# A graph kernel's first twelve microseconds: c's spread in place of idle products, none between A^T's quarters, and the first quarter of the first aggregation unscaled in single precision

## The chip, the cores and the metric

The kernel runs on one Trainium2 chip with all 8 of its cores. Each core computes two of the 16 batches at the end, but all 16 in the first stage, since its batch norms need the statistics of the whole batch; no core talks to another. The metric is the device time in microseconds of the slowest of the 8 cores. The median of three runs of the kernel before is 165.9 us.

## The reference, cut to what matters

Only the first layer is touched by the change, and of it the aggregation of the first batch. `n` is 512, `d` is 128, `features` has 16 batches.

```python
A_norm = A + jnp.eye(n, dtype=A.dtype)
deg = jnp.sum(A_norm, axis=0) + jnp.sum(A_norm, axis=1) - jnp.diagonal(A_norm)
dinv = jax.lax.rsqrt(deg)
A_hat = A_norm * dinv[:, None] * dinv[None, :]
agg = jnp.einsum('nm,bmd->bnd', A_hat, features)
x = agg.reshape(-1, d)
h = jax.nn.relu(_batchnorm(x @ W1.T + b1, g1, be1))
out = _batchnorm(h @ W2.T + b2, g2, be2)
```

A layer norm follows, then a second layer of eight Euler steps `h + dt * f(h)`, which the kernel computes as a polynomial in two matrices. Its matrices are prepared early: R is the powers of `w * d_clamped @ w.T`, and c is a column of `sigmoid(alpha) * dt / 2` that scales the adjacency matrix.

## The kernel before, in words

Almost every large product is made of three passes in a reduced format (fp32r): each operand is split into a high and a low part, and high times high, high times low and low times high are added in one bank. A product in full single precision (f32) is the other way to do it; the profile shows it as two records of one instruction.

The adjacency matrix comes transposed in four quarters of 128 rows, A_T[0] to A_T[3], one DMA each on SP's queue. Each engine runs its own written list, and semaphores tie the lists together. The head of the kernel goes so:

- **TensorE** runs seven idle products (zeros times zeros of 512 columns, `wake_clock`), the first power of R, two idle products, the second power, two idle products. Then for each quarter it waits for the DMA and transposes the quarter with four transposes of 128 columns (`transposed`, L1196); behind quarter 0 comes R's third step, behind quarter 1 two idle products, behind quarter 2 one. Then R's last step (512 columns in f32), c's spread (four transposes that turn a column of values into a row, `spread`, L1096), the first product of G (`g_mul(0)`, L1171, 512 columns in f32), and, once dinv is known, dinv's spread. After that come 24 products of the first two batches (`aggregate_first_two`, L1107), and then, in turn, `hidden(b - 1)` (six products at L1076) and `aggregate(b)` (twelve at L1141, L1142, L1145) for every batch.
- **VectorE** copies R's powers out (L754), sums the rows of each transposed quarter (L770), adds up the degrees (L778), takes the reciprocal (L781), scales quarter 0 by dinv into Ah_hi[0] (L783), and makes the four low parts Ah_lo (L787). Then it makes X_lo of batch 1 (L793) and scales the first finished aggregation (`agg_scale`, L811).
- **ScalarE** sums the columns of each quarter (L501), makes X_hi of batch 0, takes the square root of the degrees, and scales quarters 1 to 3 by dinv into Ah_hi (L507).
- **GpSimd** adds the identity to each quarter's diagonal block (L386), and makes X_lo of batch 0 (L384) between the third and the fourth of these additions.

The product of batch 0 with quarter k takes 128 columns of X as the stationary operand and Ah[k], 512 columns, as the moving one; Ah[k] is A_T[k] with each row (partition) scaled by that row's dinv. The second scaling, by column, is done by `agg_scale` on the result.

Of the kernel before, what the change touches and what calls it, by code (L numbers as in the profile page):

```python
# [24 lines left out]
P = 128  # L25
# [20 lines left out]
def gnn_core(nc, x, adj_t, adj, vectors, weights, out):  # L46
# [12 lines left out]
    with ExitStack() as ctx:  # L59
# [98 lines left out]
        wTd = at("wTd", 83, [P, D])  # L158
        f_32 = at("f_32", 83.5, [P, D])

        idle_left, idle_right = (nc.const_aps.tensor(0.0, (P, n), F32).bitcast(F32R) for n in (P, N))

        f_hi = at("f_hi", 84.5, [P, D], F32R)
# [24 lines left out]
        def sem(name):  # L188
# [13 lines left out]

        A_tr, colsum_ready, eye_added, deg_ready, sd_ready, dinv_ready = (sem(n) for n in (
            "A_tr", "colsum_ready", "eye_added", "deg_ready", "sd_ready", "dinv_ready"))
        Ah0_hi_ready, Ah_hi_ready, Ah_ready, dinv_row_mm, dinv_row_ready = (sem(n) for n in (
            "Ah0_hi_ready", "Ah_hi_ready", "Ah_ready", "dinv_row_mm", "dinv_row_ready"))
# [120 lines left out]

        F_FROM, PN_FROM, PT_FROM = 4, 4, 5


        G_SHARES = {7: 6, 8: 6, 9: 6, 10: 6, 11: 6, 12: 3, 13: 3}
        G_ADDS = {8: (0,), 9: (1,), 10: (2,), 11: (3,), 12: (4, 5), 13: (6, 7)}

        @block.sync
        def _(sp):
            sp.dma_start(vec[:], vectors).then_inc(vec_in, 16)
            for t in range(T):
                sp.dma_start(A_T[:, t], adj_t[t]).then_inc(adj_t_in[t], 16)
            sp.dma_start(x_tile(0), x[0]).then_inc(x_arrived(0)[0], 16)

            sp.wait_ge(adj_t_in[T - 1], 16)
            sp.dma_start(x_tile(1), x[1]).then_inc(x_arrived(1)[0], 16)
            sp.dma_start(raw[:], weights).then_inc(weights_in, 16)
            for b in range(2, RING):
                sp.dma_start(x_tile(b), x[b]).then_inc(x_arrived(b)[0], 16)
            sp.dma_start(A_n[:], adj).then_inc(adj_in, 16)
            for b in range(RING, B):
                if b == RING:

                    sp.wait_ge(X0_split, 1)  # L350
                elif b == RING + 1:
# [12 lines left out]
            sp.dma_start(out[:, T - 1, 0], y_out[:, T - 1, 0]).then_inc(out_sent, 16)  # L364
            sp.wait_ge(out_sent, 16 * (T + 1))

        @block.gpsimd
        def _(pool):
# [9 lines left out]
            for t in range(T):  # L378

                diag = A_T[:, t, t * P:(t + 1) * P]  # L380
                pool.wait_ge(colsum_ready, t + 1)
                pool.wait_ge(A_tr, t + 1)
                if t == T - 1:
                    pool.tensor_tensor(X_lo[:, 0], x_tile(0), X_hi[:, 0].bitcast(F32), ALU.subtract).wait_op(  # L384
                        X0_hi_ready, 1, GE).then_inc(X0_split, 1)
                pool.tensor_tensor(diag, diag, ident[:], ALU.add).then_inc(eye_added, 1)  # L386

            def x_low(b):
                pool.tensor_tensor(X_lo[:, b % 2], x_tile(b), X_hi[:, b % 2].bitcast(F32), ALU.subtract).wait_op(  # L389
# [84 lines left out]
        def _(act):  # L474
# [28 lines left out]
            act.activation(sd, deg, ACT.Sqrt).wait_op(deg_ready, 1, GE).then_inc(sd_ready, 1)  # L503

            act.wait_ge(dinv_ready, 1)
            for t in range(1, T):
                act.activation(Ah_hi[:, t], A_T[:, t], ACT.Copy, scale=dinv[:, t:t + 1]).wait_op(  # L507
                    eye_added, t + 1, GE).then_inc(Ah_hi_ready, 1)
            x_high(1)
# [219 lines left out]
        def _(dve):  # L729
# [45 lines left out]
            for part in range(1, T):  # L775
# [3 lines left out]
                dve_link, n, GE).then_inc(deg_ready, 1)  # L779

            dve.reciprocal(dinv, sd).wait_op(sd_ready, 1, GE).then_inc(dinv_ready, 1)  # L781
            dve.wait_ge(eye_added, 1)
            dve.tensor_scalar(Ah_hi[:, 0], A_T[:, 0], dinv[:, 0:1], None, ALU.mult).wait_op(  # L783
                dinv_ready, 1, GE).then_inc(Ah0_hi_ready, 1)

            def ah_low(t):
                dve.scalar_tensor_tensor(out=Ah_lo[:, t], in0=A_T[:, t], scalar=dinv[:, t:t + 1],  # L787
                                         in1=Ah_hi[:, t].bitcast(F32), op0=ALU.mult, op1=ALU.subtract).wait_op(
                                             *(Ah_hi_ready, t) if t else (Ah0_hi_ready, 1), GE).then_inc(Ah_ready, 1)

            for t in range(T):
# [276 lines left out]
        def _(pe):  # L1068
# [35 lines left out]
            def aggregate_first_two():  # L1104

                def product(b, k, left, right, *wait, start=False, stop=False):
                    done = pe.matmul(bank[b], left[:, b, k * D:(k + 1) * D], right[:, k], start=start, stop=stop)  # L1107
                    return done.wait_op(*wait, GE) if wait else done

                pe.wait_ge(X0_hi_ready, 1)  # L1110
                product(0, 0, X_hi, Ah_hi, Ah0_hi_ready, 1, start=True)
                product(0, 1, X_hi, Ah_hi, Ah_hi_ready, 1)
                product(0, 0, X_lo, Ah_hi, X0_split, 1)
                product(0, 1, X_lo, Ah_hi)
                product(0, 2, X_hi, Ah_hi, Ah_hi_ready, 2)
                product(0, 2, X_lo, Ah_hi)
                product(0, 0, X_hi, Ah_lo, Ah_ready, 1)
                product(0, 3, X_hi, Ah_hi, Ah_hi_ready, 3)
                product(0, 3, X_lo, Ah_hi)
                product(0, 1, X_hi, Ah_lo, Ah_ready, 2)  # L1120
                product(0, 2, X_hi, Ah_lo, Ah_ready, 3)
                product(1, 0, X_hi, Ah_hi, X_hi_ready, 1, start=True)
                product(1, 1, X_hi, Ah_hi)
                product(0, 3, X_hi, Ah_lo, Ah_ready, 4, stop=True).then_inc(agg_done, 1)
                product(1, 2, X_hi, Ah_hi)
                product(1, 3, X_hi, Ah_hi)
                for k in range(T):
                    product(1, k, X_hi, Ah_lo)
# [69 lines left out]

            wake_clock(7)
            r_power(0)  # L1200
            wake_clock(2)
            r_power(1)
            wake_clock(2)
            pe.wait_ge(id_ready, 1)
            for t in range(T):
                pe.wait_ge(adj_t_in[t], 16)
                transposed(bank[A_TR_BANKS[t]], A_T[:, t])
                if t == 0:
                    r_power(2)
                elif t < T - 1:  # L1210
                    wake_clock(T - 1 - t)
            r_power(3)
            pe.wait_ge(c_ready, 1)
            spread(bank[3], c_n).then_inc(c_row_mm, 1)
            g_mul(0)
            pe.wait_ge(dinv_ready, 1)
            spread(bank[5], dinv).then_inc(dinv_row_mm, 1)
# [230 lines left out]
```

## Time and profile before

| what | value |
|---|---|
| median of 3 runs | 165.9 us (165.82 to 166.12) |
| the profiled execution | 165.93 us |
| its span on core 1, the slowest | 164.3 us |
| spans of the 8 cores | 163.5 to 164.3 us |
| TensorE busy | 97% of the span |
| VectorE, ScalarE, GpSimd busy | 68%, 65%, 42% |

The span runs from the first to the last instruction of a core. The profiled execution took 1.6 us more than the span of its slowest core, which lies around the program.

### The profile page before, as it was taken

Reading aid. Unit: us, or ns where it says so; the run is one execution under the profiler, and the core shown is the slowest. Engines: PE = TensorE matmul, PEld = TensorE weight load, DVE = VectorE, ACT = ScalarE, POOL = GpSimd, SP = SyncE. Lnnn points to the kernel's source line nnn. Section 1 sums busy time; section 2 is a strip of 40 time slices with the busy share of each in tenths; the row PEclk is TensorE's granted clock in tenths of the full one; section 3 lists DMA queues with packets and bytes.
Section 4 is the critical chain, followed back from the end, with each engine's and each line's share of the span. In section 5 each row is a group of like instructions: output and inputs, shape, how many; then the busy total and the mean of one; then the engine's idle time right before and its main releaser. Section 6 shows DMA issues by size and latency. Waiting matters only on the chain.

```text
span 164.3 us, 2445 instructions; the slowest of 8 cores (163.5 to 164.3 us)
## 1 busy us (share of the span) xinstructions
PE 159.5 (97%) x802; PEld 130.5 (79%) x802; DVE 111.6 (68%) x225; ACT 107.2 (65%) x231; POOL 68.4 (42%) x69
## 2 busy tenths in 40 slices
PE   7999999999999999999999999999999999999990
PEld 6878888888888888888676655678789889999990
DVE  2289689986759668989999999889982133120343
ACT  5569799999788888656599999905761123200241
POOL 5160699969999998977700000231220000000000
PEclk9999999999999999999999999999999999999999
DMA  3779624120306000000000000000000000000003
GB/s 56 251 178 283 225 64 131 66 64 25 102 16 181 2 0 0 0 6 0 0 0 0 0 0 0 4 2 0 0 0 4 0 0 0 4 0 0 0 24 108
DMA packets 4044, 7.38 MB, mean 45 GB/s; under 512 B 448, under 2 KB 1216, under 8 KB 3904
## 3 DMA queue, kind: packets, MB, share of 16 engines
q1 hardware_dynamic: 3888, 7.15, 15.3%
q8 instruction: 7, 0.11, 0.3%
q10 hardware_dynamic: 144, 0.07, 0.1%
q14 instruction: 5, 0.04, 0.1%
HBM read 6.69 MB, written 0.52 MB: 44 GB/s over the span
## 4 chain that ended last, share of the span: by engine, by line
PE 97%; DVE 1%; ACT 0%; issue 0%
PE banks L1076 50%; PE banks L1141 8%; PE banks L1142 8%; PE banks L1145 8%; PE banks L1258 6%; PE banks L1102 3%; PE banks L1107 3%; PE banks L1267 2%; PE banks L1304 1%; PE banks L1196 1%; PE banks L1306 1%; PE banks L1310 1%; PE banks L1090 1%; PE banks L1158 1%; PE banks L1283 1%; PE banks L1096 1%
## 5 line engine op out<-in xcount | busy, mean ns | idle before, releaser
L1141 PE MATMUL banks<-Ah_hi,X_hi 128*128 128x512 f32 x56 | 21.8, 390 | 0.0
L1142 PE MATMUL banks<-Ah_lo,X_hi 128*128 128x512 f32 x56 | 21.8, 390 | 0.0
L815 DVE TENSOR_TENSOR ag_lo<-ag,ag_hi 128x512 fp32r<-128x512 f32 x15 | 17.6, 1175 | 4.6 <-ACT ag_hi L526 3.6
L389 POOL TENSOR_TENSOR X_lo<-X_ring,X_hi 128x512 fp32r<-128x512 f32 x12 | 17.8, 1484 | 6.4 <-DVE ag_lo L815 6.3
L819 DVE BATCH_NORM_STATS2 st<-zT 128x6 f32<-128x512 f32 x28 | 19.1, 682 | 0.2 <-ACT zT L533 0.2
L627 ACT ACTIVATE zT<-zT,small 128x1024 f32<-128x1024 f32 (+1 forms) x18 | 18.5, 1086 | 0.4 <-DVE small L881 0.4
L533 ACT ACTIVATE zT<-banks 128x512 f32<-128x512 f32 x32 | 17.5, 594 | 0.6 <-DVE st L829 0.5
L811 DVE TENSOR_TENSOR ag<-banks,dinv_row 128x512 f32<-128x512 f32 x16 | 11.0, 687 | 7.1 <-PE banks L1145 6.5
L1036 DVE TENSOR_TENSOR V_lo<-banks,V_hi 128x256 fp32r<-128x256 f32 x12 | 4.7, 423 | 15.6 <-ACT V_hi L701 15.6
L1145 PE MATMUL banks<-Ah_hi,X_lo 128*128 128x512 f32 x56 | 15.0, 389 | 0.0
L701 ACT ACTIVATE V_hi<-banks 128x256 fp32r<-128x256 f32 x12 | 4.4, 384 | 16.1 <-PE banks L1076 16.1
L411 POOL TENSOR_TENSOR G<-G,g_tmp 128x384 f32<-128x384 f32 (+3 forms) x15 | 13.1, 894 | 1.8 <-ACT g_tmp L557 1.3
L1076 PE MATMUL banks<-V_hi,P_hi 128*128 128x256 f32 x48 | 13.6, 283 | 0.0
L1076 PE MATMUL banks<-V_hi,P_lo 128*128 128x256 f32 x48 | 13.6, 283 | 0.0
L1076 PE MATMUL banks<-V_lo,P_hi 128*128 128x256 f32 x48 | 13.6, 283 | 0.0
L1145 PEld LDWEIGHTS banks<-Ah_hi,X_lo 128*128 128x128 f32 x56 | 10.5, 188 | 2.2
L1141 PEld LDWEIGHTS banks<-Ah_hi,X_hi 128*128 128x128 f32 x56 | 10.5, 188 | 2.1
L1142 PEld LDWEIGHTS banks<-Ah_lo,X_hi 128*128 128x128 f32 x56 | 10.5, 188 | 2.1
L887 DVE BATCH_NORM_STATS2 st<-banks 128x6 f32<-128x512 f32 x16 | 11.1, 692 | 1.2 <-PE banks L1076 1.2
L1076 PE MATMUL banks<-ag_hi,W_hi 128*128 128x512 f32 x30 | 11.7, 389 | 0.0
L1076 PE MATMUL banks<-ag_hi,W_lo 128*128 128x512 f32 x30 | 11.7, 389 | 0.0
L1076 PE MATMUL banks<-ag_lo,W_hi 128*128 128x512 f32 x30 | 11.7, 389 | 0.0
(216 smaller groups left out, 428.1 us busy)
## 6 DMA issues: line engine op xcount, KB each, us to landing
X_ring<-x SPq DMA_DIRECT2D x14, 256.0 KB, 3.0
A_T<-adj_t SPq DMA_DIRECT2D x4, 256.0 KB, 5.4
A_n<-adj SPq DMA_DIRECT2D x1, 1024.0 KB, 8.1
X_own<-x SPq DMA_DIRECT2D x2, 256.0 KB, 4.1
out<-y_out SPq DMA_DIRECT2D x3, 128.0 KB, 1.8
raw<-weights SPq DMA_DIRECT2D x1, 320.0 KB, 4.4
vec<-vectors SPq DMA_DIRECT2D x1, 73.5 KB, 1.9
out<-y_out SPq DMA_DIRECT2D x1, 64.0 KB, 1.6
```

The source lines that it names most:

```text
L389: pool.tensor_tensor(X_lo[:, b % 2], x_tile(b), X_hi[:, b % 2].bitcast(F32), ALU.subtract).wait_op(X_hi_ready, b, GE).then_inc(X_split, 1)
L411: added = pool.tensor_tensor(G_32[:, slots], G_32[:, slots], g_tmp[:, m % 2, slots], ALU.add)
L533: act.activation(zT[:, f, b], z_bank(b, f), ACT.Copy).wait_op(z_done, FH * b + f + 1, GE).then_inc(z_stored, 1)
L627: act.activation(z, z, ACT.Relu, bias=t1[:, f:f + 1], scale=s1[:, f:f + 1]).then_inc(h_ready, 1)
L811: dve.tensor_tensor(ag_32[:, b % 2], bank[b % 2], dinv_row[:], ALU.mult).wait_op(agg_done, b + 1, GE).then_inc(ag32_ready, 1)
L815: dve.tensor_tensor(ag_lo[:, b % 2], ag_32[:, b % 2], ag_hi[:, b % 2].bitcast(F32), ALU.subtract).wait_op(ag_hi_ready, b + 1, GE).then_inc ...
L819: return dve.bn_stats(st1[:, f, b], zT[:, f, b]).wait_op(z_stored, FH * b + f + 1, GE)
L887: dve.bn_stats(st2[:, 2 * j + e], o_bank(j, e)).wait_op(o_done, 2 * j + e + 1, GE).then_inc(o_read, 1)
L1076: done = pe.matmul(dst, w, m, start=begin, stop=end, skip_group_check=shared)
L1141: pe.matmul(bank[b % 2], X_hi[:, b % 2, k], Ah_hi[:, t], start=t == 0, stop=False)
L1142: pe.matmul(bank[b % 2], X_hi[:, b % 2, k], Ah_lo[:, t], start=False, stop=False)
L1145: last = pe.matmul(bank[b % 2], X_lo[:, b % 2, t * D:(t + 1) * D], Ah_hi[:, t], start=False, stop=t == T - 1)
```

## The change

Four edits, all in the head:

- behind R's first power the two idle products go, and c's spread (with its waits for c and the identity) stands there; it goes from its old place behind R's last step. Behind R's second power one idle product stays of two;
- between the transposes of A^T's quarters the three idle products go;
- quarter 0 of batch 0's aggregation is no longer three passes of X (high, low) times Ah[0] (high, low). VectorE scales the 128 columns of X by dinv (`x0_scaled`), and one f32 product of them with the unscaled A_T[0] goes into the same bank. `RAW` is the number of quarters done in this way;
- since Ah[0] is then not needed first, ScalarE makes Ah_hi in the order 1, 3, 0 and VectorE makes Ah_hi[2] and the low parts in the order 1, 2, 3, 0. GpSimd makes X_lo of batch 0 for the other three quarters alone, after all four diagonal additions.

```diff
+        RAW = 1
+        AH_HI_ORDER, AH_LO_ORDER = (1, 3, 0), (1, 2, 3, 0)
...
-                if t == T - 1:
-                    pool.tensor_tensor(X_lo[:, 0], x_tile(0), X_hi[:, 0].bitcast(F32), ALU.subtract).wait_op(
-                        X0_hi_ready, 1, GE).then_inc(X0_split, 1)
                 pool.tensor_tensor(diag, diag, ident[:], ALU.add).then_inc(eye_added, 1)
+            pool.tensor_tensor(X_lo[:, 0, RAW * D:], x_tile(0)[:, RAW * D:], X_hi[:, 0, RAW * D:].bitcast(F32),
+                               ALU.subtract).wait_op(X0_hi_ready, 1, GE).then_inc(X0_split, 1)
...
-            for t in range(1, T):
+            for t in AH_HI_ORDER:
                 act.activation(Ah_hi[:, t], A_T[:, t], ACT.Copy, scale=dinv[:, t:t + 1]).wait_op(
...
-            dve.wait_ge(eye_added, 1)
-            dve.tensor_scalar(Ah_hi[:, 0], A_T[:, 0], dinv[:, 0:1], None, ALU.mult).wait_op(
-                dinv_ready, 1, GE).then_inc(Ah0_hi_ready, 1)
+            for t in range(RAW):
+                dve.tensor_scalar(x0_scaled[:, t], x_tile(0)[:, t * D:(t + 1) * D], dinv[:, t:t + 1], None,
+                                  ALU.mult).wait_op(dinv_ready, 1, GE).then_inc(x0_scaled_ready, 1)
+            dve.tensor_scalar(Ah_hi[:, 2], A_T[:, 2], dinv[:, 2:3], None, ALU.mult).wait_op(
+                eye_added, 3, GE).then_inc(Ah2_hi_ready, 1)
...
+                for k in range(RAW):
+                    pe.matmul(bank[0], x0_scaled[:, k], A_T[:, k], start=k == 0, stop=False).wait_op(
+                        x0_scaled_ready, k + 1, GE)
...
             r_power(0)
-            wake_clock(2)
+            pe.wait_ge(c_ready, 1)
+            pe.wait_ge(id_ready, 1)
+            spread(bank[3], c_n).then_inc(c_row_mm, 1)
             r_power(1)
-            wake_clock(2)
-            pe.wait_ge(id_ready, 1)
+            wake_clock(1)
             for t in range(T):
                 pe.wait_ge(adj_t_in[t], 16)
                 transposed(bank[A_TR_BANKS[t]], A_T[:, t])
                 if t == 0:
                     r_power(2)
-                elif t < T - 1:
-                    wake_clock(T - 1 - t)
             r_power(3)
-            pe.wait_ge(c_ready, 1)
-            spread(bank[3], c_n).then_inc(c_row_mm, 1)
             g_mul(0)
```

TensorE's list before, from the first power of R to dinv's spread. L1085 and L1090 are R's steps, L1102 is an idle product, L1196 transposes a quarter, L1096 is a spread (the first c's, the second dinv's), L1171 is `g_mul(0)`:

```order
L1085 MATMUL banks<-vec,wTd 128x128
L1102 MATMUL banks<-const-float32-0.0 128x512 x2
L1090 MATMUL banks<-R_pow 128x128
L1102 MATMUL banks<-const-float32-0.0 128x512 x2
L1196 MATMUL banks<-ident,A_T 128x128 x4
L1090 MATMUL banks<-R_pow 128x256
L1196 MATMUL banks<-ident,A_T 128x128 x4
L1102 MATMUL banks<-const-float32-0.0 128x512 x2
...
L1090 MATMUL banks<-R_pow 128x512
L1096 MATMUL banks<-ident,small 128x128 x4
L1171 MATMUL banks<-R_pow 128x512
L1096 MATMUL banks<-ident,small 128x128 x4
```

The same stretch of TensorE's list in the changed program, and the first rows of the aggregation behind it (L1112 is a spread, L1213 a quarter's transposes, L1188 `g_mul(0)`, L1128 the new f32 product, L1123 the products in three passes):

```order
L1101 MATMUL banks<-vec,wTd 128x128
L1112 MATMUL banks<-ident,small 128x128 x4
L1106 MATMUL banks<-R_pow 128x128
L1118 MATMUL banks<-const-float32-0.0 128x512
L1213 MATMUL banks<-ident,A_T 128x128 x4
L1106 MATMUL banks<-R_pow 128x256
L1213 MATMUL banks<-ident,A_T 128x128 x12
L1106 MATMUL banks<-R_pow 128x512
L1188 MATMUL banks<-R_pow 128x512
L1112 MATMUL banks<-ident,small 128x128 x4
L1128 MATMUL banks<-A_T,x_scaled 128x512
L1123 MATMUL banks<-Ah_hi,X_hi 128x512
```

Five idle products fewer stand between R's first step and the last quarter, twelve transposes now stand in a row, and c's spread has moved from behind R's last step to behind its first.

VectorE's list in the changed program, from the reciprocal (L794) to the first `agg_scale` (L827). Before, it had the same rows without L797, and L799 worked on quarter 0:

```order
L794 RECIPROCAL small<-small 128x4
L797 TENSOR_SCALAR x_scaled<-X_ring,small 128x128
L799 TENSOR_SCALAR Ah_hi<-A_T,small 128x512
L803 SCALAR_TENSOR_TENSOR Ah_lo<-A_T,small,Ah_hi 128x512 x4
L809 TENSOR_TENSOR X_lo<-X_ring,X_hi 128x512
L827 TENSOR_TENSOR ag_81<-banks,dinv_row 128x512
```

One instruction of 128 columns has come in ahead of the five long ones and of everything that follows them.

## Rows read from the trace of the kernel before

**Rows 1.** The page: the span, and TensorE's busy time and share.

```profile
span 164.3 us, 2445 instructions; the slowest of 8 cores (163.5 to 164.3 us)
PE 159.5 (97%) x802; PEld 130.5 (79%) x802; DVE 111.6 (68%) x225; ACT 107.2 (65%) x231; POOL 68.4 (42%) x69
```

**Rows 2.** Cores: us from first to last instruction, mean granted clock.

```profile
core 1: 164.3 us, clock 1.000
core 4: 164.0 us, clock 1.000
```

**Rows 3.** Chain that ended last, core 1: start us, us, what (head).

```profile
1.10 3.32 PE banks L1102 x7
...
4.85 0.85 PE banks L1102 x2
...
6.13 0.85 PE banks L1102 x2
6.98 0.60 PE banks L1196 x4
7.58 0.43 PE banks L1090 x2
...
8.45 0.44 PE banks L1102 x2
...
9.55 0.44 PE banks L1196 x4
9.98 0.86 PE banks L1090 x2
10.84 0.44 PE banks L1096 x4
11.28 0.86 PE banks L1171 x2
12.14 0.44 PE banks L1096 x4
12.58 5.48 PE banks L1107 x24
18.06 1.36 PE banks L1076 x6
```

**Rows 4.** Timeline, core 1: start, busy us, engine, line, what, [idle before].

```profile
3.34 0.28 DVE L743 TENSOR_SCALAR wTd<-vec,small 128x128 f32<-128x128 f32 x1
...
8.56 2.15 DVE L770 TENSOR_REDUCE small<-banks 128x4 f32<-128x512 f32 x3
...
10.13 1.27 POOL L384 TENSOR_TENSOR X_lo<-X_ring,X_hi 128x512 fp32r<-128x512 f32 x1 [0.20 <-PE banks L1196]
...
11.22 0.18 DVE L781 RECIPROCAL small<-small 128x4 f32<-128x4 f32 x1 [0.27 <-ACT small L503]
...
11.43 0.66 DVE L783 TENSOR_SCALAR Ah_hi<-A_T,small 128x512 fp32r<-128x512 f32 x1
...
11.49 1.95 ACT L507 ACTIVATE Ah_hi<-A_T,small 128x512 fp32r<-128x512 f32 x3 [0.30 <-DVE small L781]
...
12.13 2.74 DVE L787 SCALAR_TENSOR_TENSOR Ah_lo<-A_T,small,Ah_hi 128x512 fp32r<-128x512 f32 x4
...
15.83 0.69 DVE L811 TENSOR_TENSOR ag<-banks,dinv_row 128x512 f32<-128x512 f32 x1 [0.36 <-PE banks L1107]
...
16.56 0.63 ACT L526 ACTIVATE ag_hi<-ag 128x512 fp32r<-128x512 f32 x1
```

**Rows 5.** Chain that ended last, core 2.

```profile
4.49 0.44 PE banks L1102 x2
```

**Rows 6.** Chain that ended last, core 4.

```profile
2.43 5.45 DMA A_T<-adj_t
...
8.94 0.63 PE banks L1196 x4
...
17.64 1.36 PE banks L1076 x6
```

More of the change, by code:

```diff
@@ L159, in gnn_core @@
         f_32 = at("f_32", 83.5, [P, D])
+        x0_scaled = at("x0_scaled", 72, [P, 1, D])
         idle_left, idle_right = (nc.const_aps.tensor(0.0, (P, n), F32).bitcast(F32R) for n in (P, N))
@@ L204, in gnn_core @@
             "A_tr", "colsum_ready", "eye_added", "deg_ready", "sd_ready", "dinv_ready"))
-        Ah0_hi_ready, Ah_hi_ready, Ah_ready, dinv_row_mm, dinv_row_ready = (sem(n) for n in (
-            "Ah0_hi_ready", "Ah_hi_ready", "Ah_ready", "dinv_row_mm", "dinv_row_ready"))
+        Ah2_hi_ready, Ah_hi_ready, Ah_ready, dinv_row_mm, dinv_row_ready = (sem(n) for n in (
+            "Ah2_hi_ready", "Ah_hi_ready", "Ah_ready", "dinv_row_mm", "dinv_row_ready"))
+        x0_scaled_ready = sem("x0_scaled_ready")
         al_ready, c_ready, c_row_mm, c_row_ready = (sem(n) for n in (
@@ L328, in gnn_core, with ah_high, ah_low_ready @@
         F_FROM, PN_FROM, PT_FROM = 4, 4, 5
+        RAW = 1
+        AH_HI_ORDER, AH_LO_ORDER = (1, 3, 0), (1, 2, 3, 0)
+        def ah_high(t):
+            return (Ah2_hi_ready, 1) if t == 2 else (Ah_hi_ready, AH_HI_ORDER.index(t) + 1)
+        def ah_low_ready(t):
+            return Ah_ready, AH_LO_ORDER.index(t) + 1
         G_SHARES = {7: 6, 8: 6, 9: 6, 10: 6, 11: 6, 12: 3, 13: 3}
@@ L350, in _ @@
                     sp.wait_ge(X0_split, 1)
+                    sp.wait_ge(x0_scaled_ready, 1)
                 elif b == RING + 1:
@@ L781, in _ @@
             dve.reciprocal(dinv, sd).wait_op(sd_ready, 1, GE).then_inc(dinv_ready, 1)
[L782 to L784 removed]
+            dve.wait_ge(x_arrived(0)[0], 16)
+            for t in range(RAW):
[3 more added lines that the diff above has]
+                eye_added, 3, GE).then_inc(Ah2_hi_ready, 1)
             def ah_low(t):
@@ L788, in ah_low @@
                                          in1=Ah_hi[:, t].bitcast(F32), op0=ALU.mult, op1=ALU.subtract).wait_op(
-                                             *(Ah_hi_ready, t) if t else (Ah0_hi_ready, 1), GE).then_inc(Ah_ready, 1)
-            for t in range(T):
+                                             *ah_high(t), GE).then_inc(Ah_ready, 1)
+            for t in AH_LO_ORDER:
                 ah_low(t)
@@ L1108, in product @@
                     return done.wait_op(*wait, GE) if wait else done
+                pe.wait_ge(eye_added, RAW)
+                for k in range(RAW):
+                    pe.matmul(bank[0], x0_scaled[:, k], A_T[:, k], start=k == 0, stop=False).wait_op(
+                        x0_scaled_ready, k + 1, GE)
                 pe.wait_ge(X0_hi_ready, 1)
[L1111 to L1115, printed above, removed]
+                product(0, 1, X_hi, Ah_hi, *ah_high(1))
+                product(0, 1, X_lo, Ah_hi, X0_split, 1)
+                product(0, 2, X_hi, Ah_hi, *ah_high(2))
                 product(0, 2, X_lo, Ah_hi)
-                product(0, 0, X_hi, Ah_lo, Ah_ready, 1)
-                product(0, 3, X_hi, Ah_hi, Ah_hi_ready, 3)
+                product(0, 1, X_hi, Ah_lo, *ah_low_ready(1))
+                product(0, 3, X_hi, Ah_hi, *ah_high(3))
                 product(0, 3, X_lo, Ah_hi)
[L1120 to L1124, printed above, removed]
+                product(0, 2, X_hi, Ah_lo, *ah_low_ready(2))
+                product(1, 1, X_hi, Ah_hi, X_hi_ready, 1, start=True)
                 product(1, 2, X_hi, Ah_hi)
+                product(0, 3, X_hi, Ah_lo, *ah_low_ready(3), stop=True).then_inc(agg_done, 1)
                 product(1, 3, X_hi, Ah_hi)
-                for k in range(T):
-                    product(1, k, X_hi, Ah_lo)
+                product(1, 0, X_hi, Ah_hi, *ah_high(0))
+                for k in AH_LO_ORDER:
+                    product(1, k, X_hi, Ah_lo, *ah_low_ready(k))
                 product(1, 0, X_lo, Ah_hi, X1_split, 1)
```

## The prediction

> **What bounds the kernel now.** I read the page first. TensorE is busy for 159.5 us of a span of 164.3 us [rows 1], so every other engine only matters where TensorE waits for it, and a change in the head is worth what it moves the start of TensorE's dense stream. The list of cores comes second: the spans lie between 163.5 and 164.3 us [rows 1], core 1 is the last with 164.3 and core 4 has 164.0 [rows 2]. The metric is the last core, so the head has to be read on it, and on one other kind of core.
>
> Third, the chain that ended last on core 1 [rows 3]. It never leaves TensorE: idle products, R's steps, transposes, spreads, the 24 products of the first two batches (5.48 us), and `hidden(0)` at 18.06 us. From there to the end of the span it is 164.3 - 18.06 = 146.24 us. On core 4 the same step stands at 17.64 us [rows 6], and 164.0 - 17.64 = 146.36 us. So a core's span is the start of `hidden(0)` plus some 146.3 us, whatever happened earlier: a gain in the head is kept in full to the end. That is the first thing to see.
>
> The second is TensorE's clock. The records' own granted clock says 1.000 throughout [rows 2], but durations tell its level in the head. Two idle products take 0.85 us on core 1 at 4.85 and at 6.13 us [rows 3], and the same two take 0.44 us on core 2 at 4.49 us [rows 5] and on core 1 at 8.45 us [rows 3]. The first is the lower level (1.2 GHz), the second the upper (2.4 GHz). On core 2 the clock had risen before 4.49 us, on core 1 it rose inside quarter 0's transposes: they took 0.60 us, where four transposes at the upper level take 0.44 (9.55 us) and would take 0.88 at the lower. With t at the lower level, t + (0.44 - t/2) = 0.60, so t = 0.32 and the rise was at 6.98 + 0.32 = 7.30 us. What core 1 did before it rose was idle products, R's steps, and at most one or two transposes. The core with the late rise is the slowest core.
>
> **The change part by part, on core 1.**
>
> *c's spread for two idle products.* The place is 4.85 to 5.70 us, at the lower level. Four transposes there cost 2 x 0.44 = 0.88 us against 0.85: nothing. Its old place behind R's last step, 0.44 us at 10.84 [rows 3], is freed.
>
> *One idle product fewer behind R's second power.* At 6.13 us one of the two goes, 0.43 us. Quarter 0's transposes start at 6.56 instead of 6.98. If the clock still rises at 7.30, 0.74 us at the lower level does 0.37 of 0.44, the rest takes 0.07, and they end at 7.37 instead of 7.58 us: 0.21 earlier.
>
> *No idle products between the quarters.* 0.44 at 8.45 us and one of 0.22 go from TensorE. VectorE's three last row sums took 2.15 us for three from 8.56 [rows 4], with no idle time: VectorE, not TensorE, is late there, so the degree sum follows quarter 0 and comes 0.21 earlier, no more. The reciprocal starts at 11.22 - 0.21 = 11.01 and dinv is there at 11.19 us. The cover of this edit is the arrival of the quarters: on core 4 the last quarter's transposes started at 8.94 us at its arrival [rows 6], and there nothing is gained in dinv.
>
> *TensorE until dinv.* From 7.37: 0.43 for R's third step, 3 x 0.44 for three quarters, 0.86 for R's last step, 0.86 for `g_mul(0)` [rows 3]: 7.37 + 3.47 = 10.84 us. It then waits for dinv until 11.19, a wait that before did not exist (`g_mul(0)` ended at 12.14, dinv was there at 11.40). Four transposes that start out of a wait took 0.63 us on core 4 against 0.44 [rows 3, 6]. With 0.07 us for the semaphore, an estimate from the 0.09 us between the reciprocal's end (11.40) and ScalarE's start (11.49) [rows 4], dinv's spread ends at 11.26 + 0.63 = 11.89 us.
>
> *The f32 product.* 512 columns in f32 took 0.86 us at L1171 [rows 3]; three fp32r products take 3 x 5.48/24 = 0.68 us. So it costs 0.18 us more than it replaces. What it needs: dinv, then VectorE's 0.28 us (the same form at L743, [rows 4]), so 11.22 + 0.28 = 11.50 us, before 11.89. It ends at 12.75 us. The first product in three passes needs Ah_hi[1] from ScalarE, a third of 1.95 us [rows 4] after 11.28, so 11.93 us; Ah_hi[2] from VectorE comes at 11.43 + 0.66 = 12.09 and a little; X_lo of batch 0, 1.27 us on GpSimd for 512 columns at 10.13 [rows 4], is now 384 columns and one diagonal addition later, and is ready at about 11 us. All three are ready before 12.75.
>
> *The stream.* 21 products of 0.228 us are left: 12.75 + 4.79 = 17.54 us for `hidden(0)`, against 18.06. The gain on core 1 is 0.52 us. On core 4, where the arrival holds the quarters, it is the freed 0.44 less the 0.18, 0.26 us: its span becomes 163.74, core 1's 163.78 us. So they meet, and the slowest core is 0.52 us earlier.
>
> *Where a new wait could stand.* VectorE has the 0.28 us more ahead of its long operations, about 0.21 where it overlaps, as much as it starts earlier. It would be ready for the first `agg_scale` at 15.83 - 0.36 = 15.47 us as before [rows 4], while its product is finished at 12.75 + 11 x 0.228 = 15.26: `agg_scale` no longer waits for TensorE, and starts some 0.33 us earlier than before where TensorE is 0.52 earlier. ag_hi was ready at 16.56 + 0.63 = 17.19 [rows 4]; now at 16.86, and `hidden(0)` is due at 17.54. The slack of 0.68 us holds. Ah_lo in its new order (2.74 us for four) is ready quarter by quarter from about 12.6 + 0.7 us on, ahead of its products.
>
> The sum is made against the profiled execution's own 165.93 us, which agrees with the median of 165.9: 165.93 - 0.52 = 165.4 us. Bounds of the unknown parts: if dinv's spread costs 0.44 even out of a wait, 0.19 more is gained (165.2); if the last core is one of core 4's kind, the gain is 0.26 (165.67).
>
> **The rivals.**
>
> *The clock does not rise at its old time (slower).* Between 4.85 us and 7.30 us core 1 had idle products and R's steps almost alone [rows 3]. In the changed list more than half of that stretch is transposes: 0.88 us of the spread and 0.74 of quarter 0. No core here shows a rise behind a stretch of transposes, for or against. If transposes do nothing to raise the clock, a late core goes on at the lower level: quarter 0 ends at 6.56 + 0.88 = 7.44, then 0.86, 3 x 0.88, 1.72 to 12.66, `g_mul(0)` to 14.38, the spread to 15.26, the f32 product to 16.98 us against 12.75, 4.2 us later. If the two long f32 products bring it up halfway, at 13 us, the same end is 13 + 0.69 + 0.44 + 0.86 = 14.99, 2.2 us later. So 167.6 to 169.6 us, say 168.6. It decides as soon as one of 8 cores misses its rise by over 2 us, as each later microsecond costs half of one. A weaker form, a rise later by one or two us on one core, gives 166.0 to 166.5 us.
>
> The Trainium skill, "TensorE: Matmul & The Clock Gate", Part 4, says that for a transpose the full clock "doesn't engage", as it does not count as the engine being busy in the same way. No row here shows that, and by that rule the time would be this rival's. The rows that bear on it show only that transposes run at the upper level once it is there (0.44 us for four at 9.55 us).
>
> *The arrival of the quarters decides (no change).* Core 4 waited for a quarter whose DMA took 5.45 us [rows 6]. If the slowest core is such a one, for instance because its data come still later, 0.26 us is left: 165.67 us.
>
> *The gain is eaten at the first hand-over (no change).* If VectorE's operations come 0.7 us later than worked out, `hidden(0)` waits and the gain shrinks to nothing, 165.7 to 165.9 us. For it speaks that `agg_scale` loses its 0.36 us of reserve; against it the 0.68 us that ag_hi keeps.
>
> **How the numbers follow.** The forecast, 165.4 us, has 0.58; the clock's outright failure 0.17; its weaker form 0.07; the arrival 0.12; the hand-over 0.06. I give the clock under a quarter: zeros times zeros raise it too, so it is not the numbers' own activity that is looked for, and the transposes keep the array as occupied as the idle products do. The forecast's own range is 165.15 to 165.65. For 8 in 10 the range goes from 165.1 to 167.0: it takes in all but the outright failure and small ends of the rest. A difference of 0.2% (0.33 us) is about what a measurement of this kernel can tell from none. Most of the forecast lies below 165.57; faster gets 0.55, within 0.2% 0.22 (both no-change rivals and the forecast's upper end), slower 0.23.
>
> **What would show it.** In the chain of the slowest core after: no spread between R's last step and `g_mul(0)`; dinv's spread out of a short wait at 11.2 to 11.3 us; the f32 product in 0.86 us; `hidden(0)` at 17.5 us; and 146.3 us from there to the end. Transposes of quarters 1 to 3 in 0.44 us each on all cores mean that the clock rose; 0.88 us each on any core means the first rival. A wait of TensorE ahead of `hidden(0)` means the hand-over. The prediction is wrong if any core is at the lower level beyond 7.5 us, if the f32 product costs more than 0.86 us, or if the 146.3 us grow.

## The result, and the profile after

The changed kernel takes 165.5 us (median of 17 runs, 165.07 to 166.18) against 165.83 us before (17 runs beside them, 165.46 to 166.12). The ratio is 0.9979, with a 95% interval of 0.9973 to 0.9986: 0.35 us or 0.21% faster. The forecast was 165.4 us. In some executions the cores of one die run at a lower granted clock (187 to 188 us here); ratios and mean spans leave these out, medians do not.

The page of the profile after, same lines as [rows 1]; this execution took 165.5 us:

```profile
span 163.8 us, 2434 instructions; the slowest of 8 cores (163.0 to 163.8 us)
PE 158.1 (97%) x795; PEld 128.2 (78%) x795; DVE 111.1 (68%) x226; ACT 107.0 (65%) x231; POOL 68.6 (42%) x69
```

The cores, as in [rows 2] (us from the first to the last instruction, mean granted clock):

```profile
core 1: 163.3 us, clock 1.000
core 2: 163.8 us, clock 1.000
```

Core 1, the slowest before at 164.3 us, is now at 163.3. The slowest is core 2. To see why, first the chain that ended last on core 1, which answers to [rows 3] (start us, us, what; L1101 and L1106 are R's steps, L1112 a spread, L1118 an idle product, L1213 a quarter's transposes, L1128 the f32 product, L1123 the three-pass products, L1092 `hidden`):

```profile
4.85 0.85 PE banks L1112 x4
5.70 0.43 PE banks L1106 x2
6.13 0.43 PE banks L1118
6.56 0.63 PE banks L1213 x4
...
7.21 0.46 DVE small L783
...
8.23 0.76 DVE small L783 x2
8.99 0.35 issue
9.34 0.69 DVE small L783
...
10.85 0.62 PE banks L1112 x4
11.48 0.86 PE banks L1128 x2
12.34 4.79 PE banks L1123 x21
17.12 1.36 PE banks L1092 x6
```

Up to the start of quarter 0 the head is as worked out: the spread takes the 0.85 us of the two idle products, and quarter 0's transposes start at 6.56. (Between R's first step and the last quarter six idle products have gone, two, one and three; the text ahead of the prediction says five.) The clock again rises inside quarter 0's transposes, but earlier than worked out: they take 0.63 us, so by the prediction's own formula the rise is at 6.94 us, not 7.30, and they end at 7.19 instead of 7.37. Then the chain leaves TensorE for VectorE's row sums, which it did not do before. `hidden(0)` starts at 17.12 us, 0.94 earlier than in [rows 3], where 0.52 was forecast.

The timeline of core 1 after, as in [rows 4] (start, busy us, engine, line, what, idle before it and what ended it):

```profile
8.15 1.88 DVE L783 TENSOR_REDUCE small<-banks 128x4 f32<-128x512 f32 x3
...
10.53 0.18 DVE L794 RECIPROCAL small<-small 128x4 f32<-128x4 f32 x1 [0.27 <-ACT small L516]
...
10.85 0.62 PE L1112 MATMUL banks<-ident,small 128*128 128x128 f32 x4 [0.22 <-DVE small L794]
...
14.89 0.69 DVE L827 TENSOR_TENSOR ag<-banks,dinv_row 128x512 f32<-128x512 f32 x1
15.62 0.63 ACT L539 ACTIVATE ag_hi<-ag 128x512 fp32r<-128x512 f32 x1
```

The three row sums start at 8.15 instead of 8.56 us and take 1.88 us where they took 2.15 [rows 4], and the reciprocal starts at 10.53 instead of 11.22: 0.69 us earlier, not 0.21. The new wait of TensorE for dinv is there, 0.22 us. VectorE's first `agg_scale` has no idle time before it, as forecast, and ag_hi is ready at 16.25, 0.87 ahead of `hidden(0)`.

Now core 2 after, the slowest, its chain:

```profile
1.97 5.45 DMA A_T<-adj_t
...
7.55 0.63 PE banks L1213 x4
...
8.25 0.63 PE banks L1213 x4
...
8.90 0.63 PE banks L1213 x4
9.53 0.86 PE banks L1106 x2
10.39 0.86 PE banks L1188 x2
11.25 0.46 PE banks L1112 x4
11.71 0.86 PE banks L1128 x2
12.57 4.80 PE banks L1123 x21
17.37 1.53 PE banks L1092 x6
```

Here the transfer of quarter 1 (5.45 us from its issue at 1.97) holds TensorE until 7.55 us, and each later quarter is taken out of a wait, in 0.63 us. After the last quarter the two long f32 steps and the spread follow without a gap. This is the kind of core 4 before [rows 6]. The DMA of a quarter stands in the chain of five of the 8 cores now; before it stood in the chain of two. `hidden` takes 1.53 us for its six products against 1.36, a first hand-over that is late by 0.17 us. The timeline of core 2 shows why: ScalarE stood idle for the weights' DMA, and what it does for the first batch came behind.

```profile
14.46 0.42 ACT L524 ACTIVATE W_hi<-raw 128x256 fp32r<-128x256 f32 x1 [0.47 <-DMA raw<-weights]
...
16.95 0.69 DVE L831 TENSOR_TENSOR ag_lo<-ag,ag_hi 128x512 fp32r<-128x512 f32 x1 [0.79 <-ACT ag_hi L539]
...
17.70 0.50 PE L1092 MATMUL banks<-ag_lo,W_hi 128*128 128x512 f32 x1
```

ag_lo is finished at 17.64 us, and the third product of `hidden(0)` starts behind it, at 17.70. On core 1 `hidden` takes 1.36 us, with no such wait.

### The profile page after: what moved, and what is told of

It is laid out like the page before. It is cut to its first block, busy times and chain, and to the rows that moved or that the text cites. A ratio compares the mean times of both kernels' runs of the same rounds, so it can differ in the third digit from the quotient of the medians.

```text
span 163.8 us, 2434 instructions; the slowest of 8 cores (163.0 to 163.8 us)
## 1 busy us (share of the span) xinstructions
PE 158.1 (97%) x795; PEld 128.2 (78%) x795; DVE 111.1 (68%) x226; ACT 107.0 (65%) x231; POOL 68.6 (42%) x69
## 4 chain that ended last, share of the span: by engine, by line
PE 93%; DMA 3%; DVE 1%; SPq 0%; issue 0%; ACT 0%
PE banks L1092 50%; PE banks L1158 8%; PE banks L1159 8%; PE banks L1162 8%; PE banks L1272 6%; DMA A_T<-adj_t 3%; PE banks L1123 3%; PE banks L1281 2%; PE banks L1318 1%; PE banks L1213 1%; PE banks L1320 1%; PE banks L1324 1%; PE banks L1175 1%; PE banks L1297 1%; PE banks L1312 1%; PE banks L1106 1%
## 5 line engine op out<-in xcount | busy, mean ns | idle before, releaser
L402 POOL TENSOR_TENSOR X_lo<-X_ring,X_hi 128x512 fp32r<-128x512 f32 x12 | 18.3, 1528 | 6.8 <-DVE ag_lo L831 6.6
L831 DVE TENSOR_TENSOR ag_lo<-ag,ag_hi 128x512 fp32r<-128x512 f32 x15 | 16.9, 1126 | 4.7 <-ACT ag_hi L539 3.5
L827 DVE TENSOR_TENSOR ag<-banks,dinv_row 128x512 f32<-128x512 f32 x16 | 11.0, 686 | 6.5 <-PE banks L1162 6.5
L1092 PE MATMUL banks<-V_hi,P_hi 128*128 128x256 f32 x48 | 13.6, 283 | 0.0
L1092 PE MATMUL banks<-V_hi,P_lo 128*128 128x256 f32 x48 | 13.6, 283 | 0.0
L1092 PE MATMUL banks<-V_lo,P_hi 128*128 128x256 f32 x48 | 13.6, 283 | 0.0
L903 DVE BATCH_NORM_STATS2 st<-banks 128x6 f32<-128x512 f32 x16 | 11.1, 693 | 1.3 <-PE banks L1092 1.3
L1092 PE MATMUL banks<-ag_lo,W_hi 128*128 128x512 f32 x30 | 11.8, 393 | 0.0
L1092 PE MATMUL banks<-ag_hi,W_hi 128*128 128x512 f32 x30 | 11.7, 389 | 0.0
L1092 PE MATMUL banks<-ag_hi,W_lo 128*128 128x512 f32 x30 | 11.7, 389 | 0.0
## 6 DMA issues: line engine op xcount, KB each, us to landing
vec<-vectors SPq DMA_DIRECT2D x1, 73.5 KB, 1.9
```

What stands on the lines that cost most here:

```text
L827: dve.tensor_tensor(ag_32[:, b % 2], bank[b % 2], dinv_row[:], ALU.mult).wait_op(agg_done, b + 1, GE).then_inc(ag32_ready, 1)
L831: dve.tensor_tensor(ag_lo[:, b % 2], ag_32[:, b % 2], ag_hi[:, b % 2].bitcast(F32), ALU.subtract).wait_op(ag_hi_ready, b + 1, GE).then_inc ...
L903: dve.bn_stats(st2[:, 2 * j + e], o_bank(j, e)).wait_op(o_done, 2 * j + e + 1, GE).then_inc(o_read, 1)
L1092: done = pe.matmul(dst, w, m, start=begin, stop=end, skip_group_check=shared)
```

## The experiments

Theory A: what the change gives comes from TensorE's list of the head, above all from the idle products that stood between the quarters and kept the last quarter's transposes, and so dinv, back; after it the arrival of the quarters is the bound on the slowest core. Theory B: it comes from starting the aggregation with a product that needs no scaled A. Beside these stood the question that the prediction left open, whether transposes raise the clock. All kernels ran beside runs of the kernel before on the same chip. With each ratio stands the mean span over all cores, less that of the kernel before beside it. It tells small steps apart better than the slowest core does: by the scatter of the runs it is good to 0.05 to 0.08 us (0.3 for the two kernels of over 167 us).

| kernel | median us | before us | ratio, 95% interval | mean span, us against before |
|---|---|---|---|---|
| product only | 166.05 | 165.85 | 1.0010 (1.0000 to 1.0021) | +0.18 |
| lists only | 165.48 | 165.85 | 0.9988 (0.9969 to 1.0007) | -0.28 |
| gaps only | 165.56 | 165.85 | 0.9983 (0.9974 to 0.9992) | -0.23 |
| two queues | 167.79 | 165.85 | 1.0104 (1.0084 to 1.0124) | +0.95 |
| transposes first | 165.32 | 165.72 | 0.9977 (0.9968 to 0.9986) | -0.34 |
| no idle left | 165.26 | 165.72 | 0.9971 (0.9960 to 0.9983) | -0.45 |
| vectors apart | 167.31 | 165.72 | 1.0097 (1.0081 to 1.0112) | +0.63 |
| changed, again | 165.42 | 165.72 | 0.9987 (0.9975 to 0.9999) | -0.37 |
| step in the wait | 165.89 | 165.86 | 0.9999 (0.9989 to 1.0008) | -0.04 |
| no idle, again | 165.47 | 165.86 | 0.9976 (0.9966 to 0.9986) | -0.48 |
| gaps filled | 165.54 | 165.86 | 0.9989 (0.9979 to 0.9998) | -0.29 |
| transposes alone | 165.61 | 165.86 | 0.9988 (0.9978 to 0.9998) | -0.22 |

**The f32 product alone.** The changed kernel with TensorE's list of before:

```diff
             r_power(0)
-            pe.wait_ge(c_ready, 1)
-            pe.wait_ge(id_ready, 1)
-            spread(bank[3], c_n).then_inc(c_row_mm, 1)
+            wake_clock(2)
             r_power(1)
-            wake_clock(1)
+            wake_clock(2)
```

with the idle products between the quarters and c's spread behind R's last step as before.

> The f32 product, the scaled 128 columns and the new orders of Ah alone; TensorE's list of the head (idle products, place of c's spread) is that of before. Theory A (the gain comes from TensorE's list, that is from the quarters' transposes coming earlier): TensorE never waits for dinv here, so the f32 product only costs its 0.18 us: 165.9 to 166.1, ratio 1.000 to 1.002. Theory B (the gain comes from starting the aggregation with work that needs no scaled A): 165.5, ratio 0.998.

It came out at 1.0010, at the edge of what the ratio can tell, and 0.18 us longer in the mean over cores, the very 0.18 us by which 0.86 exceeds three products of 0.228. Theory B in its plain form has fallen: without the new list TensorE has work until dinv is there, and the product only costs.

**The lists alone.** The kernel before with the change's list for TensorE, and quarter 0 in three passes:

```diff
             r_power(0)
-            wake_clock(2)
+            pe.wait_ge(c_ready, 1)
+            pe.wait_ge(id_ready, 1)
+            spread(bank[3], c_n).then_inc(c_row_mm, 1)
             r_power(1)
-            wake_clock(2)
+            wake_clock(1)
...
-                elif t < T - 1:
-                    wake_clock(T - 1 - t)
```

> The head's list of the change alone (c's spread early, five idle products fewer), quarter 0 in three passes as before. Theory A: all of the gain, perhaps 0.1 to 0.2 us more than with the f32 product, since only cores that wait for dinv could use it: 165.3 to 165.5, ratio 0.997 to 0.998. Theory B: little of it, as TensorE would wait for Ah: 165.7 to 165.9, ratio 0.999 to 1.000.

The median, 165.48 us, is that of the whole change. The interval takes in 1, because of one run of 167.11 us in which no core's span exceeded 164.0; the mean span, -0.28 us of the changed kernel's -0.37, does tell it from the kernel before. So most of the gain is the list's. But the extra 0.1 to 0.2 us that I expected of it did not come. Chain of core 1 of this kernel (L783 scales quarter 0 into Ah_hi[0], L1107 are all 24 products, L1076 is `hidden`):

```profile
10.68 0.76 DVE Ah_hi L783
...
11.48 5.75 PE banks L1107 x24
17.23 1.36 PE banks L1076 x6
```

The chain now goes through Ah_hi[0], which on core 1 before was ready before TensorE came to it, and the 24 products, which start out of that wait, take 5.75 us instead of 5.48 [rows 3]. With the f32 product it is 0.86 + 4.79 = 5.65 us. So with the new list the product no longer costs 0.18 us but gives something back: 0.10 us by these two chains, 0.09 by the mean spans, which is about what two such means can tell. That is what is left of theory B, and the two parts of the change are not independent.

**Only the gaps.** The kernel before without the idle products between the quarters:

```diff
                 if t == 0:
                     r_power(2)
-                elif t < T - 1:
-                    wake_clock(T - 1 - t)
             r_power(3)
```

> Only the three idle products between the quarters go; everything else is the kernel before. Theory A: a late core gets dinv up to 0.6 us earlier, a core whose quarters arrive late gets nothing, and c's spread still stands behind R's last step: about half of the gain, 165.6 to 165.7, ratio 0.998 to 0.999. A rival (VectorE's row sums, not the transposes, were late, as I had worked out): no difference, 165.8 to 165.9.

0.9983, clearly faster than before, and 0.23 us in the mean span, of the 0.37 that the whole change gave. The rival here was my own working, and it has fallen. The kernel before shows it too, once the row sums are asked for one by one. The last two of them on core 1, before (L770) and after the change (L783):

```profile
9.37 1.35 DVE L770 TENSOR_REDUCE small<-banks 128x4 f32<-128x512 f32 x2
...
8.75 1.28 DVE L783 TENSOR_REDUCE small<-banks 128x4 f32<-128x512 f32 x2
```

One takes 0.68 or 0.69 us. Before, the three started at 8.56, 9.37 and 10.03 us, the last right behind the end of the last quarter's transposes (9.55 + 0.44 = 9.99, [rows 3]). After, they start at 8.15, 8.75 and 9.34, some 0.60 us apart: this is VectorE on its own, with each record overlapping the next a little. At that pace the last one before would have started at 9.75. So 0.28 us of waiting for TensorE was hidden in a group that looked busy for 2.15 us without a gap.

**The gaps filled again in the changed kernel.** The opposite edit:

```diff
                 if t == 0:
                     r_power(2)
+                elif t < T - 1:
+                    wake_clock(T - 1 - t)
```

> The changed kernel with the three idle products put back between the quarters. If they are what kept the last quarter's transposes back, dinv comes 0.2 to 0.5 us later on late cores and TensorE reaches dinv's spread without a wait: 165.6 to 165.8, ratio 0.9985 to 1.000. If the rest of the list is what counts: 165.4 to 165.5, ratio 0.9975 to 0.998.

0.9989 and -0.29 us in the mean span: between the changed kernel (-0.37, measured on another chip) and the kernel before, nearer to the changed one. So the idle products between the quarters seem to cost more with the old list (0.23 us) than with the new one (0.08). That late arrivals cover part of them there is my reading and not shown, and the intervals of this kernel and the changed one overlap, so the size is not settled. Against the kernel without its last idle product (further down), measured on the same chip, the step is clear: that kernel gained 0.48 us, so these three idle products and the last one together cost 0.19.

**Do transposes raise the clock?** The changed kernel with six of the seven idle products at the start replaced by transposes of zeros:

```diff
-            wake_clock(7)
+            wake_clock(1)
+            pe.wait_ge(id_ready, 1)
+            for _ in range(6):
+                for u in range(2):
+                    pe.transpose(bank[0][:, u * P:(u + 1) * P], idle_left.bitcast(F32), ident[:])
             r_power(0)
```

> The changed kernel, with one idle product kept at the start and the other six replaced by twelve transposes of zeros (two take as long as one idle product). Nothing but transposes, R's small steps, c's spread and one idle product then stands before quarter 0. Theory A (transposes raise the clock like any other work of TensorE): every core shows four transposes in 0.44 us at the latest by quarter 1, and the time stays at 165.4 to 165.7 us, ratio 0.997 to 0.999. Rival (transposes do nothing to raise it; what raised it in the changed kernel were the idle products in front): the cores stay at the lower level past 11 us, 168 to 171 us, ratio above 1.01.

165.32 us, 0.9977, and no core stays at the lower level. TensorE's timeline of core 5 of this kernel (L1220 are the new transposes, L1112 c's spread):

```profile
1.10 0.77 PE L1118 MATMUL banks<-const-float32-0.0 128*128 128x512 f32 x1 [1.10 <-PEq L1427]
1.78 2.79 PE L1220 MATMUL banks<-ident,const-float32-0.0 128*128 128x128 f32 x12
...
4.99 1.06 PE L1112 MATMUL banks<-ident,small 128*128 128x128 f32 x4
...
6.13 0.47 PE L1118 MATMUL banks<-const-float32-0.0 128*128 128x512 f32 x1
```

The idle product at 6.13 us takes 0.47 us as a record, the first one took 0.77: the upper level against the lower. Between 1.78 us and the rise stand sixteen transposes and two small steps of R. But on all 8 cores the first record at the upper level started between 5.6 and 6.5 us, a narrower stretch than in the kernel before, where one core had risen before 4.49 [rows 5] and one at 7.30. It could have meant that transposes raise the clock only with help from products. So the last kernel has no idle product left at all:

```diff
-            wake_clock(7)
+            pe.wait_ge(id_ready, 1)
+            wake_transposes(14)
             r_power(0)
...
-            wake_clock(1)
+            wake_transposes(2)
```

> The changed kernel with no idle product at all: sixteen transposes of zeros in their place, fourteen at the start (which then waits for the identity, some 0.6 us longer) and two behind R's second power. With twelve transposes for six of the seven, the rise came within 5.7 to 6.4 us on all 8 cores, while in the changed kernel it was spread from before 5 us to 7.3 us; so transposes may raise the clock, but not just as idle products do. If they raise it alike and that was chance: rises spread over some 3 us again, the latest some 0.6 us later, 165.3 to 165.8 us. If they need help from products: the lower level on some cores past 8 us, above 166 us.

165.61 us, 0.9988. TensorE's timeline of core 6 of this kernel (L1123 are the transposes of zeros, L1101 R's first step, L1112 c's spread):

```profile
1.78 3.19 PE L1123 MATMUL banks<-ident,const-float32-0.0 128*128 128x128 f32 x14 [1.78 <-POOL ident L384]
4.79 0.40 PE L1101 MATMUL banks<-vec,wTd 128*128 128x128 f32 x2
5.03 0.60 PE L1112 MATMUL banks<-ident,small 128*128 128x128 f32 x4
```

R's first step takes 0.40 us here and 0.63 on most other cores, the spread 0.60 against 1.06: core 6 was at the upper level from about 4.9 us, with fourteen transposes ahead of it and nothing else. The last cores, 5 and 7, rose at some 7.6 us. That is as wide a stretch as in the kernels before (4.1 to 7.3 us) and after (4.4 to 7.3), and TensorE starts 0.68 us later here, at 1.78 us. So transposes alone raise the clock, and the rival that held the slow side of my forecast has fallen. No kernel was run that leaves TensorE idle there, so this alone does not show that the clock needs work to rise; the next experiment bears on that. With the rival falls, for this chip and these single-precision transposes, the rule of the Trainium skill, "TensorE: Matmul & The Clock Gate", Part 4, that the full clock "doesn't engage" for a transpose: the measurement decides against it.

**Where the arrival is the bound: two queues.** The changed kernel, with quarters 1 and 3 issued from ScalarE's queue:

```diff
-            for t in range(T):
+            for t in range(0, T, 2):
                 sp.dma_start(A_T[:, t], adj_t[t]).then_inc(adj_t_in[t], 16)
...
+            for t in range(1, T, 2):
+                act.dma_start(A_T[:, t], adj_t[t]).then_inc(adj_t_in[t], 16)
             act.activation(al, vec[:, AL:AL + T], ACT.Sigmoid).wait_op(vec_in, 16, GE).then_inc(al_ready, 1)
```

> The changed kernel, with quarters 1 and 3 of the transposed adjacency matrix issued from ScalarE's queue at the program's start and quarters 0 and 2 from SP's. The last quarter is issued about 1 us earlier. Theory A with the arrival as the new bound on the slowest core: if the issue decides the arrival, the last quarter comes 0.5 to 1 us earlier and the slowest core gains 0.2 to 0.4 us: 165.1 to 165.3, ratio 0.995 to 0.997. If the transfer itself decides (1 MB in 5.5 us), nothing: 165.5, ratio 0.998.

Neither of the two cases came: 1% slower. The chain of core 5, the slowest of this kernel (L1215 transposes, L1108 R's steps):

```profile
1.49 6.60 DMA A_T<-adj_t
8.09 0.14 issue
8.23 1.09 PE banks L1215 x4
9.32 0.85 PE banks L1108 x2
10.17 1.85 PE banks L1215 x12
```

Quarter 0, issued at the same time as before, landed 6.60 us after its issue. Of the other three one landed 2.8 us after its issue, a quarter of ScalarE's queue that TensorE takes later, and the last 7.0 us after it. So the two queues share the transfer, and the quarter that is needed first no longer comes first. TensorE's timeline of the same core shows what came of that, and under it the busy time of TensorE and the granted clock (0.87, 0.50) in two stretches:

```profile
4.60 0.60 PE L1114 MATMUL banks<-ident,small 128*128 128x128 f32 x4
...
8.23 1.09 PE L1215 MATMUL banks<-ident,A_T 128*128 128x128 f32 x4 [2.30 <-DMA A_T<-adj_t]
...
7.00:8.00 1.00, 0.00 (x0) 0.87 0.56 201
8.00:9.00 1.00, 0.77 (x4) 0.50 0.21 80
```

At 4.60 us four transposes took 0.60 us as a record, the upper level. After a wait of 2.30 us four take 1.09: the clock had fallen, inside the wait, and the granted clock stays at 0.50 until 11.1 us. It came back within the following twelve transposes (1.85 us, where the lower level would give 2.64 and the upper 1.32), behind a stretch in which TensorE did almost nothing but transposes. On this core the lower level costs 0.46 us in quarter 0 (1.09 against 0.63), 0.42 in R's third step (0.85 against 0.43) and 0.53 in the twelve transposes, 1.41 us together. In this execution the three cores whose clock fell like this (mean granted clock 0.985) have spans of 166.0 to 166.3 us, the other five 164.3 to 165.6.

**The vectors apart.** The changed kernel with the small vectors' load on ScalarE's queue, so that SP's starts with quarter 0:

```diff
-            sp.dma_start(vec[:], vectors).then_inc(vec_in, 16)
...
+            act.dma_start(vec[:], vectors).then_inc(vec_in, 16)
```

> The changed kernel, with the small load of the vectors issued from ScalarE's queue, so that SP's queue issues all four quarters 0.43 us earlier, in their old order. Theory A: if the arrival is the bound and goes with the issue, the slowest core gains 0.2 to 0.4 us: 165.1 to 165.3, ratio 0.995 to 0.996. If the transfer itself sets it: no change, 165.4 to 165.6. If the vectors land later beside the quarters, R's first power is late: 165.7 or more.

The third case, and larger than expected: 1% slower. The chain of core 0 of this kernel starts with it:

```profile
1.06 4.36 DMA vec<-vectors
```

The 73.5 KB took 1.8 to 2.7 us on the 8 cores before, ahead of the quarters, and take 3.0 to 4.4 us beside them; R's first step waits for them. But the size of the loss is the clock's. On core 0 the clock was at the upper level when that step came, at 6.10 us, behind a wait of 1.68 us, and it fell at 7.9 us, while TensorE was working; the twelve transposes of the last three quarters then took 2.37 us, where the upper level would give 1.32. Cores 4 and 6 show it side by side: the vectors took 3.92 and 3.97 us, core 4 was at the lower level behind the wait and past 8 us and has a span of 165.5 us, core 6 was at the upper level and has 164.1.

Both attempts to shorten the arrival fail for two reasons. What is issued beside the quarters on another queue shares their transfer, so that what is needed first comes later; and behind the wait that this puts into TensorE's list several cores are still, or again, at the lower level. That the arrival bounds the slowest core is therefore read from the chains and not shown by an experiment that lifts it.

**The last idle product.** The changed kernel without it:

```diff
             r_power(1)
-            wake_clock(1)
             for t in range(T):
```

> The changed kernel without the last idle product behind R's second power (0.43 us at the lower level). Theory A (the arrival of the quarters now sets dinv on the slowest core): no gain, 165.4 to 165.6, ratio 0.997 to 0.998. Rival (TensorE's list still sets it on late cores): 0.1 to 0.3 us faster than the changed kernel, ratio below 0.9970.

> The changed kernel without its last idle product once more, as the measure for the one with the step in the wait. Expected as measured before: 165.2 to 165.4, ratio 0.9965 to 0.998.

> The changed kernel as it is, as the measure for the three beside it. Expected as measured before: 165.4 to 165.6, ratio 0.9973 to 0.9986.

Without it the ratio was 0.9971 and, the second time, 0.9976; the changed kernel gave 0.9987 beside the first of these and 0.9979 in its own 17 runs. The mean span is 0.08 us below that of the changed kernel beside it. All the intervals overlap. It is the best version that I ran, but it can't be told from the changed one, which is what theory A says of a step that the arrival covers. The profiles agree: in both of the changed kernel's, the slowest core (163.8 and 163.9 us) has a quarter's DMA in its chain.

**A step in the wait.** The same kernel with R's last step ahead of the last quarter:

```diff
                 if t == 0:
                     r_power(2)
-            r_power(3)
+                elif t == T - 2:
+                    r_power(3)
```

> The changed kernel without its last idle product, and R's last step (0.86 us) moved from behind the last quarter's transposes to ahead of them, where TensorE mostly waits for the quarter. Theory A (on cores held by the arrival TensorE still has 1.72 us of f32 products behind the last quarter, while dinv needs some 1.5 us): the step fills the wait, and such a core starts dinv's spread 0.1 to 0.3 us earlier: 165.0 to 165.3, ratio 0.9950 to 0.9970. Rival (the step is in the way when the quarter comes, up to 0.86 us late, and dinv with it): 165.5 to 165.8, ratio 0.998 to 1.000.

The rival held, and more: 0.9999, all of the gain lost (the mean span is -0.04 us, where the kernel without the moved step had -0.48). The chain of core 0:

```profile
8.51 0.86 PE banks L1106 x2
9.37 0.45 PE banks L1213 x4
...
9.85 0.70 DVE small L783
...
11.36 0.62 PE banks L1112 x4
```

The step holds the last quarter's transposes until 9.37 us, dinv follows them, and TensorE waits for dinv for 0.7 us, with `g_mul(0)` alone behind the quarter. It is what the idle products between the quarters did, now done by useful work.

## Why the prediction was right, and which step of it failed

*The frame held.* From `hidden(0)` to the end core 1 needs 163.3 - 17.12 = 146.18 us, where 146.24 was read before: the head's gain is kept in full. The clock rose within its old stretch, with transposes where idle products had stood, as the likeliest case had it. c's spread in their place cost nothing (0.85 us), the f32 product took the 0.86 us of `g_mul(0)`, the 21 products 4.79, and dinv's spread out of a wait 0.62 (0.63 was taken).

*The step that failed* is "VectorE, not TensorE, is late there". I read three row sums as one busy stretch of 2.15 us. The second and the last of them had waited for TensorE, 0.28 us together, so the idle products between the quarters were on the path to dinv. Removing them alone gave 0.23 us in the mean over cores, where I had put nothing.

*A term that was mis-sized* is "if the clock still rises at 7.30". On core 1 it rose at 6.94, and quarter 0's transposes ended 0.39 us earlier instead of 0.21. No cause for that is shown: from core to core the rise lies anywhere between 4.1 and 7.3 us before and 4.4 and 7.3 after, and one execution's time should not have been taken for a fixed one. Together the two account for dinv: its last three row sums start 0.41 us earlier and take 0.27 less, which with rounding gives 0.69 instead of 0.21. For `hidden(0)` it is 0.94 instead of 0.52, since the spread starts 0.14 us behind dinv, where 0.07 was taken.

*The rival of the arrival came in beside the forecast.* I had let both kinds of core meet at 163.74 and 163.78 us. The core with the late clock came to 163.3; the slowest is now one whose quarter arrived late, core 2 with 163.8. The price of that kind was right: from the start of the last quarter's transposes to `hidden(0)` core 4 took 17.64 - 8.94 = 8.70 us before [rows 6], core 2 takes 17.37 - 8.90 = 8.47 after and core 4 17.08 - 8.63 = 8.45, so 0.23 to 0.25 less, where 0.26 was worked out. That 165.4 was forecast and 165.5 measured is thus in part luck: the core of the sum gained 0.42 us more than its sum and did not set the time, and another kind of core, on which the hand-over at `hidden(0)` took 0.17 us more, ended where that sum had put core 1. The hand-over had been priced as a rival, but by VectorE's being late; on core 2 it was ScalarE, behind the weights' DMA. The 0.35 us measured lie between the 0.26 us worked out for a core held by the arrival and the 0.52 us of the forecast.

*The f32 product's price* was right, 0.18 us, and shown alone. That it gives some 0.10 us back with the new list, since a list in three passes would wait for Ah_hi[0], I had not seen: I had priced it against three products that run without a wait.

What stays open: how the gain divides between c's move and the idle product behind R's second power. The lists alone and the gaps alone differ by 0.05 us in the mean span, less than the experiments can tell.

## What to carry to other kernels

A filler (an idle product that keeps an engine busy) in front of an operand that another engine waits for is on the path, even where the engine that runs it has nothing better to do. The same holds for useful work, if it is in the way when the next operand arrives. Ask for the start of each instruction before you call an engine late: a group's busy time hides waits between instructions that overlap. Where eight cores are each held by something else, work out the gain core by core, since the slowest afterwards need not be the slowest before. And when you move a transfer early in a kernel, look at what the new wait does to TensorE's clock before you put the loss down to the transfer.

## What the runs showed of the hardware that I had not expected

- Transposes alone raise TensorE's clock to the upper level: on one core fourteen of them, 3.19 us, and nothing else stood ahead of the rise, and all 8 cores ended within 164.0 us.
- A wait of 2.30 us in the head took a core from the upper level to the lower one (granted clock 0.50 from 7.7 to 11.1 us). On another core, which had waited for 1.68 us, the clock fell 1.8 us after work had begun again.
- A 73.5 KB load issued beside four loads of 256 KB on another queue took 3.0 to 4.4 us instead of 1.8 to 2.7, and quarter 0, in two queues of two, 6.60 us until its landing on the slowest core.
- Three row sums of 128x512 on VectorE, 0.68 to 0.69 us each as records, start some 0.60 us apart when nothing holds them.
